# Counting the edges of each node block by two digits of the block number

### What is the reference?

```python
row, col = (edge_index[0], edge_index[1])
xj = node_features[col]
s = xj[:, :64]
v = xj[:, 64:].reshape(e, 32, 3)
...
msg = jnp.concatenate([m0, m1.reshape(e, 96)], axis=-1)
agg = jax.ops.segment_sum(msg, row, num_segments=n)
...
return node_features + upd
```

### What was edited?

The block number is split into its high part (number over 4: 0 to 12, 13 values) and its low part (4 values). VectorE marks the two parts apart, 64 columns at a step, arranged by the column's place in its chunk. For each group of 8 chunks, TensorE multiplies the high marks of 8 edge columns (8 times 13 are 104 output partitions) by their low marks (8 times 4 are 32 output columns), four products per group, accumulated over the chunk's four columns. Of the 104 by 32 results the blocks on the diagonal, where both marks are of the same chunk, are the counts. VectorE copies all 1,616 result columns to SBUF, and 32 small float32 products with a shifted identity (`place_hist`) pick the diagonal blocks and put each count on its block's partition. Some column arithmetic moves with it: the shifts of `row_i` and `col_i` by `s_colsplit` and the product with `is_real` now stand before the copy of the counts, and the copy to `block_b` stands after the marks.

```diff
@@ -27,7 +27,9 @@
 TILES = 4
 RUN = 16
 RUN_BITS = RUN.bit_length() - 1
-COUNTED = 16
+LOWS = 4
+LOW_BITS = LOWS.bit_length() - 1
+GCHUNKS = 8
 SLOTS4 = 4
 REC = 8
 PARTS = 2 * REC
@@ -76,9 +78,16 @@
     COLS = CHUNKS * TILES
     Q = TILES * P
     UNITS = CHUNKS // 4
+    HIGHS = NB // LOWS + 1
+    HROWS = GCHUNKS * HIGHS
+    CGROUPS = -(-CHUNKS // GCHUNKS)
+    COUNTS = CHUNKS // (2 * GCHUNKS)
+    LAST_CHUNKS = CHUNKS - COUNTS * 2 * GCHUNKS
+    assert 0 < LAST_CHUNKS < GCHUNKS and COUNTS % 2 == 1 and HROWS <= P and CGROUPS * GCHUNKS <= BANK
+    assert BANK % (GCHUNKS * LOWS) == 0 and CGROUPS * GCHUNKS * LOWS <= 4 * BANK
     assert SLOTS4 == 4 and UNIT == SLOTS4 * TILES and NB * 2 <= UNITS
     EDGES = OPEN_AT + NB
-    assert (Q + NB * (RUN - 1)) // RUN + NB <= P and COLS % COUNTED == 0 and CHUNKS <= BANK and NB < OPEN_AT
+    assert (Q + NB * (RUN - 1)) // RUN + NB <= P and CHUNKS <= BANK and NB < OPEN_AT
     FULL = E // P
     REST = E - FULL * P
     assert 0 < REST < P and FULL < COLS and NB % 2 == 1 and NB > 3
@@ -220,7 +227,8 @@
         ZEROS = 8
         assert ZERO % ZEROS == 0
         zero = carve_s([ZERO // ZEROS])
-        of_block = [carve_s([COUNTED // 2, NB, 2], BF16) for _ in range(2)]
+        of_high = [carve_s([TILES, 2 * GCHUNKS, HIGHS], BF16) for _ in range(2)]
+        of_low = [carve_s([TILES, 2 * GCHUNKS, LOWS], BF16) for _ in range(2)]
         of_unit = [carve_s([UNIT, NB], BF16) for _ in range(4)]
         ones_row = carve_s([CHUNKS])
         next_base = carve_s([CHUNKS])
@@ -236,6 +244,8 @@
         from_run = [carve_s([P], BF16) for _ in range(8)]
         steps = carve_s([CHUNKS, 3], BF16)
         pass_words = carve_s([SLOTS4 * TILES * RUN * REC])
+        hist = pass_words[0:HROWS, 0:CGROUPS * GCHUNKS * LOWS].rearrange("p (g c b) -> p g c b", c=GCHUNKS, b=LOWS)
+        place_hist = pass_words[0:HROWS, CGROUPS * GCHUNKS * LOWS:CGROUPS * GCHUNKS * LOWS + HROWS * LOWS].rearrange("p (r b) -> p r b", b=LOWS)
         spread_words = [pass_words[:, k * TILES * RUN * REC:(k + 1) * TILES * RUN * REC] for k in range(SLOTS4)]
         picked = [pass_words[:, k * UNIT * NB:(k + 1) * UNIT * NB].rearrange("p (c k) -> p c k", k=NB) for k in range(2)]
         spread_i = [w.bitcast(I32).rearrange("p (t j w) -> p t j w", j=RUN, w=REC) for w in spread_words]
@@ -247,7 +257,8 @@
         lower = carve_s([P])
         lower_b = carve_s([P], BF16)
         next_one = carve_s([P])
-        two_of = carve_s([NB])
+        high_b, low_b = same_lane, block_b
+        run_of_i = run_of.bitcast(I32)
         base_of = carve_s([EDGES])
         open_of = carve_s([EDGES])
         place_of = carve_s([EDGES])
@@ -317,6 +328,7 @@
         rstd = carve_g([1])
 
         psum = ctx.enter_context(nc.psum_tensor("psum", [P, 8, BANK], F32))
+        count_psum = psum[:, 0:4, :].rearrange("p b c -> p (b c)")
         lane_mask = [psum[:, 4 + h, 0:SLOTS4 * TILES * RUN].bitcast(I32).rearrange("p (t j) -> p t j", j=RUN) for h in range(2)]
 
 
@@ -558,33 +572,27 @@
...
-            g.iota(bucket_two, [[1, NB], [0, 2]], base=0, channel_multiplier=0, allow_small_or_imprecise_dtypes=True).then_inc(s_const, 1)
-            pool.wait_ge(s_const, 9)
+            pool.wait_ge(s_const, 8)
-            g.affine_select(out=two_of, in_=ones_mat[:, 0:NB], pattern=[[-2, NB]], compare_op=ALU.is_ge, fill=0.0,
-                            base=0, channel_multiplier=1).then_inc(s_const, 1)
-            pool.wait_ge(s_const, 12)
-            g.affine_select(out=two_of, in_=two_of, pattern=[[2, NB]], compare_op=ALU.is_ge, fill=0.0,
-                            base=1, channel_multiplier=-1).then_inc(s_const, 1)
-            pool.wait_ge(s_const, 14)
+            pool.wait_ge(s_const, 11)
-            pool.wait_ge(s_const, 17)
+            pool.wait_ge(s_const, 14)
@@ -980,6 +988,8 @@
             v.memset(col_i[:, FULL:COLS], 0)
             v.memset(attr_s[:, FULL:COLS, :], 0.0).then_inc(s_pad, 1)
             v.memset(zero, 0.0).then_inc(s_zero, 1)
+            v.memset(place_hist, 0.0)
+            v.memset(hist[:, CGROUPS - 1, :, :], 0.0)
             v.memset(ones_row, 1.0)
             v.memset(next_base, 0.0)
             v.memset(wn_v, 0.0).then_inc(s_nw, 1)
@@ -988,6 +998,7 @@
             last.then_inc(s_w2, 1)
             dve.wait_ge(s_const, CONSTS)
             dve.wait_ge(s_w2, 1)
+            v.tensor_copy(place_hist[:, :, LOWS - 1], ident[0:HROWS, 0:HROWS]).then_inc(s_hist, 1)
             v.tensor_copy(lower_b, lower)
             v.tensor_copy(iota_b, iota[:, :])
             v.tensor_copy(base_of[:, 0:NB + 1], lower[:, 0:NB + 1])
@@ -1003,17 +1014,25 @@
             dve.wait_ge(s_src, 32)
             v.tensor_scalar(block_i, row_i, BITS, None, ALU.arith_shift_right).then_inc(s_v, 1)
             dve.wait_ge(s_v, 1)
-            v.tensor_copy(block_b, block_i).then_inc(s_blocks, 1)
-            dve.wait_ge(s_blocks, 1)
-
-
-            def mark_counted(i, h, first=False):
+            v.tensor_scalar(pos_i, block_i, LOW_BITS, None, ALU.arith_shift_right).then_inc(s_parted, 1)
+            v.tensor_scalar(run_of_i, block_i, LOWS - 1, None, ALU.bitwise_and).then_inc(s_parted, 1)
+            dve.wait_ge(s_parted, 1)
+            v.tensor_copy(high_b, pos_i).then_inc(s_parted, 1)
+            dve.wait_ge(s_parted, 2)
+            v.tensor_copy(low_b, run_of_i).then_inc(s_parted, 1)
+            dve.wait_ge(s_parted, 4)
+
+            def mark_counted(i, h, chunks=2 * GCHUNKS, first=False):
                 if not first:
                     dve.wait_ge(s_counted, i * 2 + h - 1)
-                cols = block_b[:, ds(i * 2 * COUNTED + h * COUNTED, COUNTED)].rearrange("p (n t) -> p n t", t=2)
-                v.tensor_tensor(of_block[h], spread(cols, 2, NB), spread(bucket_two, 1, COUNTED // 2), ALU.is_equal).then_inc(s_counting, 1)
-
-            COUNTS = COLS // COUNTED
+                at = ds((i * 2 + h) * 2 * GCHUNKS * TILES, chunks * TILES)
+                highs = high_b[:, at].rearrange("p (c t) -> p t c", t=TILES)
+                lows = low_b[:, at].rearrange("p (c t) -> p t c", t=TILES)
+                v.tensor_tensor(of_low[h][:, :, 0:chunks, :], spread(lows, 3, LOWS),
+                                spread(spread(bucket_no[:, 0:LOWS], 1, chunks), 1, TILES), ALU.is_equal)
+                v.tensor_tensor(of_high[h][:, :, 0:chunks, :], spread(highs, 3, HIGHS),
+                                spread(spread(bucket_no[:, 0:HIGHS], 1, chunks), 1, TILES), ALU.is_equal).then_inc(s_counting, 1)
+
             mark_counted(0, 0, first=True)
             mark_counted(0, 1, first=True)
             v.tensor_scalar(row_i, row_i, P - 1, None, ALU.bitwise_and).then_inc(s_rowlow, 1)
@@ -1021,20 +1040,32 @@
             with dve.Fori(1, COUNTS // 2) as i:
                 for h in range(2):
                     mark_counted(i, h)
-            if COUNTS % 2:
-                mark_counted(COUNTS // 2, 0)
-
-
-            dve.wait_ge(s_counted, COUNTS)
+            mark_counted(COUNTS // 2, 0)
+            mark_counted(COUNTS // 2, 1, chunks=LAST_CHUNKS)
+            dve.wait_ge(s_counting, COUNTS + 1)
+            v.tensor_copy(block_b, block_i).then_inc(s_blocks, 1)
+            dve.wait_ge(s_dst, 32)
+            dve.wait_ge(s_rowpay, 1)
+            v.tensor_tensor(pay[:, FULL:COLS, 0], pay[:, FULL:COLS, 0], is_real, ALU.mult).then_inc(s_pays, 1)
+            v.tensor_scalar(row_i, col_i, BITS, None, ALU.arith_shift_right).then_inc(s_colsplit, 1)
+            dve.wait_ge(s_colsplit, 1)
+            v.tensor_scalar(col_i, col_i, P - 1, None, ALU.bitwise_and).then_inc(s_colsplit, 1)
+
+            dve.wait_ge(s_blocks, 1)
+            dve.wait_ge(s_counted, COUNTS + 1)
             k0 = slice(0, NB)
-            v.tensor_copy(counted2[0:2 * NB, :], psum[0:2 * NB, 0, 0:CHUNKS]).then_inc(s_two, 1)
+            whole = (CGROUPS - 1) * GCHUNKS * LOWS
+            v.tensor_copy(hist[:, 0:CGROUPS - 1, :, :].rearrange("p g c b -> p (g c b)"), count_psum[0:HROWS, 0:whole])
+            v.tensor_copy(hist[0:LAST_CHUNKS * HIGHS, CGROUPS - 1, 0:LAST_CHUNKS, :].rearrange("p c b -> p (c b)"),
+                          count_psum[0:LAST_CHUNKS * HIGHS, whole:whole + LAST_CHUNKS * LOWS]).then_inc(s_two, 1)
             dve.wait_ge(s_merged2, 1)
-            v.tensor_copy(counted[k0, :], psum[k0, 1, 0:CHUNKS]).then_inc(s_v, 1)
+            v.tensor_copy(counted.rearrange("p (g c) -> p g c", c=GCHUNKS)[k0, :, :],
+                          psum[k0, 4, 0:CGROUPS * GCHUNKS].rearrange("p (c g) -> p g c", c=GCHUNKS)).then_inc(s_v, 1)
             dve.wait_ge(s_v, 2)
-            v.tensor_tensor_scan(upto[k0, :], ones_row[k0, :], counted[k0, :], 0.0, ALU.mult, ALU.add).then_inc(s_v, 1)
+            v.tensor_tensor_scan(upto[k0, :], ones_row[k0, :], counted[k0, 0:CHUNKS], 0.0, ALU.mult, ALU.add).then_inc(s_v, 1)
             dve.wait_ge(s_v, 3)
             v.tensor_copy(upto_i[k0, :], upto[k0, :]).then_inc(s_v, 1)
```

(49 more changed lines are left out.)

### What does the profiler show before the change?

The page is one execution under the profiler, slowest core; times in us unless marked ns, Lnnn a source line. Parts: engine busy times, 40 slices in busy tenths (PEclk is TensorE's granted clock), DMA queues, the critical chain, the costliest instruction groups (busy, mean ns, idle before and its releaser), DMA issues.

```text
span 3517.4 us, 83900 instructions
## 1 busy us (share of the span) xinstructions
PE 3007.9 (86%) x17711; PEld 2364.6 (67%) x17711; DVE 3046.3 (87%) x6235; ACT 2877.3 (82%) x10551; POOL 2367.9 (67%) x2443
## 2 busy tenths in 40 slices
PE   7777777677774678999999999999999999999976
PEld 6566653333334677878778777777777777777764
DVE  6766679999983447999999999999999999999978
ACT  2455559999994667999999999999999999999975
POOL 1233336777775777777777777777777777777760
PEclk9999998988887999999999999999999999999998
DMA  3011111111117666666666666666666666666681
GB/s 147 19 39 39 39 37 46 51 51 50 51 51 196 181 180 177 174 178 171 171 174 172 171 172 171 171 171 171 171 173 170 172 173 174 171 173 173 170 136 21
DMA packets 272698, 465.95 MB, mean 132 GB/s; under 512 B 156777, under 2 KB 181821, under 8 KB 272317
## 3 DMA queue, kind: packets, MB, share of 16 engines
q0 software_dynamic: 122496, 419.30, 44.0%
q1 hardware_dynamic: 149949, 44.44, 5.4%
HBM read 414.61 MB, written 48.97 MB: 132 GB/s over the span
## 4 chain that ended last, share of the span: by engine, by line
DVE 25%; PE 25%; issue 22%; DVEq 9%; ACT 6%; POOL 6%; DMA 4%; ACTq 1%; SPq 1%; POOLq 0%
DVEq L1245 7%; PE psum L1592 5%; DVE space L1310 5%; POOL space L657 4%; PE psum L1593 4%; DVE space L1323 3%; PE psum L1595 3%; DVE space L1249 3%; PE psum L1629 2%; ACT xall L747 2%; DVE space L1255 2%; DVE space L1318 2%; DVE space L1266 2%; POOL edge_table L638 2%; DMA space<-node_table,space 2%
## 5 line engine op out<-in xcount | busy, mean ns | idle before, releaser
L657 POOL DMA_INDIRECT space<-node_table,space x1712 | 1816.5, 1061 | 562.9 <-issue 466.6
L1592 PE MATMUL psum<-space 128*128 128x192 f32 x3424 | 907.7, 347 | 209.8 <-DVE space L1266 209.7
L915 ACT ACTIVATE space<-psum,space 128x64 f32<-128x64 f32 x3136 | 712.4, 406 | 155.0 <-PE psum L1629 115.5
L1593 PE MATMUL psum<-space 128*128 128x160 f32 x3424 | 751.3, 301 | 0.0
L1592 PEld LDWEIGHTS psum<-space 128*128 128x128 f32 x3424 | 529.1, 193 | 299.4 <-DVE space L1249 210.3
L815 ACT ACTIVATE space<-space 128x160 f32<-128x160 f32 x1712 | 605.4, 459 | 141.7 <-DMA space<-node_table,space 117.1
L1595 PE MATMUL psum<-space 128*128 128x96 f32 x3424 | 616.7, 262 | 0.0
L1593 PEld LDWEIGHTS psum<-space 128*128 128x128 f32 x3424 | 610.1, 192 | 0.0
L1595 PEld LDWEIGHTS psum<-space 128*128 128x128 f32 x3424 | 563.9, 192 | 0.0
L829 ACT ACTIVATE space<-iota,space 128x128 f32<-128x128 f32 x1712 | 554.9, 423 | 0.0
L638 POOL DMA_INDIRECT edge_table<-xall x404 | 393.8, 975 | 139.4 <-issue 95.0
(11 more groups left out here) (250 smaller groups left out, 4826.4 us busy)
## 6 DMA issues: line engine op xcount, KB each, us to landing
space<-node_table,space POOLq DMA_INDIRECT x1712
node_table<-space SPq DMA_DIRECT2D x48, 224.0 KB
edge_table<-space SPq DMA_DIRECT2D x8, 888.0 KB, 18.8
space<-edge_table SPq DMA_DIRECT2D x428, 16.0 KB
edge_table<-xall POOLq DMA_INDIRECT x404, 2.2
space<-in_x_dram SPq DMA_DIRECT2D x49, 80.0 KB, 1.8
xall<-in_x_dram SPq DMA_DIRECT2D x1, 3840.0 KB
out_dram<-space SPq DMA_DIRECT2D x49, 66.2 KB
```

The source lines that it names most:

```text
L657: g.indirect_dma_start(out=feat[r][:, j, :], out_offset=None, in_=nodes, in_offset=bass.IndirectOffsetOnAxis(ap=col_of[r][:, j:j + 1].bitc ...
L915: last = a.activation(prod_ss[h][:, :, n2 * (BANK // S) + k], psum[:, n % SRING, k * S:(k + 1) * S], ACT.Copy, scale=agg0[p][:, at:at + 1])
L1592: t.matmul(to, hot[r][:, j, :], feat[r][:, j, 0:SUMS], start=(n == 0), stop=False, skip_group_check=True)
L1593: t.matmul(to[:, 0:D], hot[r][:, j, :], feat[r][:, j, DIST_AT:DIST_AT + D], start=False, stop=False, skip_group_check=True)
```

### How long did it take before?

| what | us |
|---|---|
| median of 3 runs | 3525.77 (3524.06 to 3527.97) |
| the profiled execution's own time | 3519.18 |
| its span | 3517.4 |
| TensorE busy | 3007.9 (86%) |
| VectorE busy | 3046.3 (87%) |
| ScalarE busy | 2877.3 (82%) |
| GpSimd busy | 2367.9 (67%) |
| first mark of the counting stage starts | 16.50 |
| copy of the counts starts (line 1030) | 102.45 |
| last sorting table copied (line 1103) starts | 128.01 |

### What happened to the run time?

The edit saved 1.1% of the run time.

The changed kernel takes 3488.89 us, the median of 4 runs (3484.36 to 3490.46), against 3526.87 us for the kernel before, measured beside it (3524.06 to 3532.56). The ratio is 0.9887, with a 95% interval from 0.9873 to 0.9901, so the change saves 38.0 us (34.9 to 44.8 by the interval). The profiled execution took 3489.65 us.

The account below looks back on a forecast made before the run. The chain of VectorE and TensorE turns in counting was taken to hold up everything to the sorting tables. Merged counts copied by 67.4 us instead of 105.3, 38 us less, gave 3488 us, 8 in 10 between 3479 and 3498 us.

Parts of the forecast that it names:

- The two engines take turns: Old counting stage: two marks take VectorE 1.23 us, then it idles 0.46 us for TensorE; turns start 1.69 us apart.
- The new marks cost about 1.04 ns a value: New counting loop on VectorE: 832 and 256 values, 0.1 us overhead each, about 1.36 us a step, 35.5 us in all.
- The products hide: New counting loop: eight TensorE products a step, at 0.09 us each, hide under VectorE's marks of about 1.36 us.
- The fixed work behind the marks: After the marks: block cast and two column passes 3 us, PSUM copy about 1.9 us, 32 float32 products 7.5 us.
- three more passes: Before the first mark: three more whole-row VectorE passes at 1.0 us; POOL's three constants fewer save about 1 us.
- The sum: First mark near 18.5 us, last one's end near 54, merged counts copied by 67.4 us instead of 105.3: 38 us less.
- The stages behind move as a block: Stages behind the counting should move as a block, so what the counting chain loses leaves the end.
- The way to slower that was named: Transfer or granted clock sets the stages behind, and VectorE's two marks cost thrice the estimate: 3535 us; slower given 0.02.

### Why was the prediction right?

The forecast was 3488 us, with 3479 to 3498 us as its range; measured were 3488.89 us against 3526.87 for the kernel before. The main cause: in the kernel before, TensorE loaded a new set of weights for every two edge columns, 808 times at 0.087 us, to multiply them by a single column of ones; now 204 products do all the counting, under the marks of VectorE, which themselves are fewer. The stage from the first mark to the copy of the counts fell from 86.0 to 37.3 us. Runs show both halves. In the old kernel an additional small mark (0.26 us) after each of the 101 marks moved the copy of the counts, at 102.45 us, by only 0.34 us, so VectorE did not set the pace, and four buffers of marks instead of two took the copy to 88.5 us with TensorE busy 19.94 of 20 us, so 72 us of the stage were products and 14 us the hand-over between two buffers. In the changed kernel a second low mark in each step lengthened the stage by 7.5 us, and the products made twice by 7.6 us instead of the 17.7 us of products added (204 at 0.087 us), so VectorE sets the pace and TensorE's work hides beneath it.

**The two engines take turns (right).** The forecast read the old stage as turns of 1.69 us in which VectorE idles 0.46 us for TensorE. That is what it was. It did not separate the hand-over from the products; the four buffers did, 14.0 us of 86.

**The new marks cost about 1.04 ns a value (the size right, the reason not).** The forecast took this from a mark of 784 values that takes 965 ns, against 0.57 us for the same number of values in pairs. That row alone gives 1.04 only with a fixed part of 0.15 us, where the forecast adds 0.1, and its own terms (1088 values at 1.04 ns and twice 0.1 us) add up to 1.33 us a step and not to its 1.36. Measured, 832 values take 1018 ns and 256 take 421 ns, so 1.04 ns a value and 0.16 us fixed, part of which the next instruction overlaps. With two buffers a step is 1.32 us, and first to last mark 34.3 us where 35.5 was forecast. The reason was given as an odd innermost length. The low marks have 4 values innermost, an even length, and cost the same: 64 values take 219 ns and 256 take 421, 1.05 ns a value. In pairs, 196 values take 255 ns and 784 take 568, 0.53 ns a value. What the fast layout alone has is two true neighbours on the last axis of every operand; in the slow ones the column number repeats along it with step zero. The Trainium skill, in "VectorE: DVE Perf Modes", section "What auto-detection actually checks", states that a two-source operation handles two values a cycle if all its tensors are 16-bit with step one. By that rule the pairs are fast and a column number spread over 13 or 4 values with step zero is not; the traces agree, 0.53 ns a value against 1.04.

**The products hide (right, and cheaper than taken).** The forecast had 0.09 us each. A product of 98 weight columns by one column took 0.087 us in the unbroken train, and one of 104 by 32 columns took 0.087 us too: 32 columns of results for the price of one. With 52 weight columns by 16 it was about 0.05 us, so the weights set the price. The Trainium skill, in "TensorE: Matmul & The Clock Gate", section "LDWEIGHTS (loading the stationary operand)", gives the load as the number of weight columns over 1.2 in ns. By that an estimate is 82 ns for 98 columns and 87 ns for 104; the traces have 87 for both, so the rule holds for the second and is 5 ns short for the first.

**The fixed work behind the marks (right in kind, partly oversized).** Forecast: 3 us of passes, 1.9 us of copy, 7.5 us for 32 float32 products. Measured: 2.9, 1.82 and 5.9 us. Ahead of the marks the forecast had three more passes at 1.0 us and about 1 us back from GpSimd's fewer constants; VectorE's first pass starts at 13.42 us instead of 14.44, and the first mark is 1.72 us later. The float32 products were priced by neighbours of 128 by 64 columns at 0.25 us; at 49 by 51 columns they take 0.18 us. The two column passes behind the marks were a loss that need not be: put back where VectorE waits anyway, they let the tables come 1.9 us earlier.

**The sum.** Forecast was a gain of 38 us at the head of the stages behind, and the traces show 41.3 us there; the difference is 1.6 us from the float32 products, 1.2 us from the marks, 0.3 us from the first mark, which came at 18.22 us and not 18.5, and small parts. The measured gain of the whole, 38.0 us with an interval of 34.9 to 44.8, holds both numbers; that it met the forecast to 1 us is partly luck.

**The stages behind move as a block (right within a few us).** The first pair of profiles seemed to say otherwise, 41.3 us gained at the head and 29.8 us left in the span. Most of that was the choice of executions: the profiled one of the kernel before was 7.7 us faster than the median of its kernel. By the medians 38.0 us are left. With the changed kernel held back by 41.5 us ahead of its marks, the whole took 3521.08 us against 3521.09 for the kernel before, so the changed code costs the stages behind nothing. That run doesn't show whether an earlier start costs them something: the blocks of the last stage stood 44.46 to 44.66 us apart in the four profiles with the new counting stage and no delay, and 44.40 to 44.46 us in the four others, one profile for each kernel. The 3.3 us between 41.3 and 38.0 stay open. The way to slower that was named, that a transfer or the clock holds the stages behind in place and the marks cost thrice, did not come: a step of the two marks took 1.32 us, and the sort started as soon as its tables were there.

### What carries over to other kernels?

A product with few moving columns pays for loading its weights: 0.087 us with 98 weight columns by 1 and with 104 by 32, about 0.05 us with 52 by 16. Where one column of ones is multiplied, splitting the key in two digits and taking the product of two sets of marks gives many counts for that price, and it makes fewer marks too. Reckon both engines' floors before such a change: here the old turn hid a VectorE whose marks in the loop follow each other in 0.66 us (two take 1.23, one 0.57), so by an estimate (101 such marks, 67 us of the old 86) fewer products alone would have saved about 19 of the 49 us, and the rest needed fewer marks.

When one pair of profiles gives back less than the chain of the changed stage gained, first compare the profiled executions with the medians of their kernels. Then hold the new kernel back by the gained time and run both: equal times say that the new code does not slow the stages behind, though not that an earlier start is free. Keep the innermost axis of every operand of a bf16 comparison on true neighbours where it can be had: that halved the price of a value. And leave passes that fill a wait where they are, or move them only if the wait goes.

### What was not expected of the hardware?

The granted TensorE clock between 100 and 400 us was 1.00 (the level of 2.4 GHz) in the profiles of the kernel before, of the changed kernel and of the old kernel with four buffers. It was between 0.50 (the level of 1.2 GHz) and 0.57 in the five others: the old kernel with additional marks, and the changed kernel with the low marks twice, with the products twice, delayed, and with the column passes moved back. The work there is nearly the same. For the changed kernel with the products twice, the busy times from 200 to 300 us (the window, its length, busy us and instructions of TensorE's products, its weight loads, VectorE, ScalarE and GpSimd, then the granted clock, the DMA share and GB/s) are

```profile
200.00:300.00 100.00, 77.58 (x381) 62.13 (x380) 67.67 (x76) 50.71 (x190) 35.05 (x74) 0.50 0.12 40
```

and yet four products of 128 by 196 columns take 0.86 us at 303 us there, as in the changed kernel at a granted clock of 1.00, where also the next product starts 0.66 us after the first of them as here, and the sort's marks (line 1146) took the same time: from the first to the last of the 101 it is 381.5 us (99.2 to 480.7) against 381.0 us (91.6 to 472.6). What decides the level, and why the rows of the products don't show it, stays open.
